# Row stage of a second layer norm: GpSimd's subtraction given to VectorE, ScalarE's rounding for every triple, three buffers

**Trace summary.** How to read it: one execution, slowest core, us unless ns; L and a number is a source line. 1 busy time by engine, 2 the same in 40 slices (tenths; PEclk the granted TensorE clock), 3 DMA queues, 4 the chain that set the end, 5 groups by cost and what they waited for, 6 DMA issues and landing times.

```text
span 1091.6 us, 27590 instructions
## 1 busy us (share of the span) xinstructions
PE 909.3 (83%) x8357; PEld 776.8 (71%) x8358; DVE 704.3 (65%) x1913; ACT 353.7 (32%) x680; POOL 496.8 (46%) x390
## 2 busy tenths in 40 slices
PE   6887867935513189999999999999999999999995
PEld 4664537934502178888888888888888888888884
DVE  8916894699689956666565757565655555565642
ACT  1102434635610043434343434232333333232321
POOL 5773440015400126565655556554546454545543
PEclk9996997965655589999999999999999999999998
DMA  6660034063390036565655555434444443444442
GB/s 183 182 158 1 1 68 88 3 228 122 128 227 8 9 91 133 111 130 114 131 116 127 118 127 108 83 65 80 71 78 68 78 75 71 73 72 78 69 67 29
DMA packets 128656, 102.89 MB, mean 94 GB/s; under 512 B 84219, under 2 KB 116354, under 8 KB 128226
## 3 DMA queue, kind: packets, MB, share of 16 engines
q0 software_dynamic: 26448, 39.21, 20.8%
q1 hardware_dynamic: 78460, 47.49, 17.6%
q10 hardware_dynamic: 23704, 15.65, 5.0%
HBM read 48.86 MB, written 32.49 MB: 75 GB/s over the span
## 4 chain that ended last, share of the span: by engine, by line
PE 66%; DVE 18%; DMA 5%; issue 4%; POOL 4%; ACT 1%; DVEq 1%; SPq 0%; POOLq 0%; ACTq 0%
PE PS L1290 11%; PE PS L1291 10%; PE PS L1292 10%; PE PS L1306 10%; PE PS L1305 10%; PE PS L1307 10%; DMA arena<-in_table,idx 4%; PE PS L1224 3%; DVE arena L1018 2%; DVE arena L904 2%; DVE arena L1017 2%; DVE stats L798 1%; POOL arena L393 1%; DVE stats_all L870 1%; DVE arena L808 1%
## 5 line engine op out<-in xcount | busy, mean ns | idle before, releaser
L476 POOL DMA_INDIRECT out_rows<-arena,sid x128 | 237.0, 1852 | 292.4 <-DVE arena L1108 254.8
L632 ACT ACTIVATE arena<-PS,b_sb 128x256 f32<-128x256 f32 x512 | 215.0, 471 | 436.8 <-PE PS L1292 432.9
L1290 PE MATMUL PS<-arena 128*128 128x256 f16 x1024 | 280.5, 274 | 32.2 <-DMA arena<-arena 18.9
L1291 PE MATMUL PS<-arena 128*128 128x256 f16 x1024 | 280.3, 274 | 0.0
L1292 PE MATMUL PS<-arena 128*128 128x256 f16 x1024 | 280.2, 274 | 0.0
L1306 PE MATMUL PS<-arena 128*128 x1024 | 279.1, 273 | 0.0
L1307 PE MATMUL PS<-arena 128*128 x1024 | 279.1, 273 | 0.0
L1305 PE MATMUL PS<-arena 128*128 x1024 | 279.1, 273 | 0.0
L1100 DVE SCALAR_TENSOR_TENSOR arena<-PS,arena 128x512 f32<-128x512 f32 x64 | 44.3, 691 | 245.0 <-issue 234.2
L462 POOL DMA_INDIRECT arena<-rows,sid x128 | 137.7, 1076 | 126.8 <-DVEq L1056 85.0
L1087 DVE TENSOR_TENSOR arena<-arena 128x512 f16<-128x512 f32 x256 | 177.7, 694 | 8.8
(11 more groups left out here) (222 smaller groups left out, 982.8 us busy)
## 6 DMA issues: line engine op xcount, KB each, us to landing
ring_arena<-in_wts SPq DMA_DIRECT2D x28, 512.0 KB, 3.8
out_rows<-arena ACTq DMA_DIRECT2D x1, 7296.0 KB, 24.5
ring_arena<-in_xP SPq DMA_DIRECT2D x18, 384.0 KB, 3.8
arena<-arena SPq DMA_DIRECT2D x4, 1024.0 KB, 13.5
rows<-arena ACTq DMA_DIRECT2D x1, 3840.0 KB, 14.1
rows<-arena ACTq DMA_DIRECT2D x1, 2304.0 KB, 10.2
arena<-in_wts SPq DMA_DIRECT2D x4, 512.0 KB, 5.7
arena<-rows,sid POOLq DMA_INDIRECT x128, 2.8
```

Source lines behind the costliest of these rows:

```text
L476: pool.indirect_dma_start(out, bass.IndirectOffsetOnAxis(ap=sid[:, c:c + 1], axis=0), ys[k % 2][:, D * u:D * (u + 1)], None, compute_op=AL ...
L632: nc.scalar.activation(hg[q][:, 256 * c:256 * (c + 1)], bank(2 + q, 256, 256 * c), ACT.Gelu, bias=b1_sb[:, bass.ds(e * FCH + (2 * q + c), 1)],
L1290: t.matmul(dst, hi, xhi[s][:, 256 * c:256 * (c + 1)], start=c == 0, stop=False)
L1291: t.matmul(dst, hi, xlo[s][:, 256 * c:256 * (c + 1)], start=False, stop=False)
```

**Timings so far.**

| what | value |
|---|---|
| time, median of 3 runs (lowest, highest) | 1089.6 us (1089.44, 1090.23) |
| profiled execution: its time, its span | 1093.42 us, 1091.6 us |
| TensorE busy (matmuls) | 909.3 us, 83% of the span |
| VectorE busy | 704.3 us, 65% |
| ScalarE busy | 353.7 us, 32% |
| GpSimd busy | 496.8 us, 46% |
| chain that ended last | TensorE 66%, VectorE 18%, DMA 5%, GpSimd 4%, ScalarE 1% |
| on it: scaling L904, GpSimd L449 | 2%, 1% |
| row stage in the timeline | first scaling at 234.62 us; last copy from PSUM begins at 293.51 us |

**Computes.**

```python
h = h + _L0_attn_ref(_layernorm(h, axis=-1), ...)
h = h + _L0_ffn_ref(_layernorm(h, axis=-1), ...)

# _layernorm
    return (x - m) / jnp.sqrt(v + eps)
# _L0_ffn_ref
    gate = jax.nn.softmax(flat_x @ w_gate.T, axis=-1)
    topk_scores, topk_idx = jax.lax.top_k(gate, TOP_K)
    h = jax.nn.gelu(jnp.einsum('td,edh->teh', flat_x, W1) + b1, approximate=False)
    y = jnp.einsum('teh,ehd->ted', h, W2) + b2
```

**Change tried.** The row stage leaves GpSimd. VectorE scales every triple and then does the subtraction of the triple before it (`rows_low`), ScalarE rounds every triple, and there are three buffers instead of two for the scaled rows, for the transposes in PSUM and for their copies; TensorE transposes two triples ahead of the gate product instead of one. The f32 buffers move to the start of the arena.

```diff
--- before.py
+++ after.py
@@ -210,9 +210,9 @@
-        xT_sb = [A16[:, 6 * 4096 + 1536 * s:6 * 4096 + 1536 * (s + 1)] for s in range(2)]
+        x64 = [A[:, 768 * s:768 * (s + 1)] for s in range(3)]
+        xT_sb = [A16[:, 2 * 768 * (s + 3):2 * 768 * (s + 4)] for s in range(3)]
         XT = 7 * 2048
-        x64 = [A[:, XT + 768 * s:XT + 768 * (s + 1)] for s in range(2)]
         GE = TILES * E
         assert XT + 4 * GE <= OH and 3 * GE <= 2048
         g_log, g_ex, sel1, sel2 = [A[:, XT + GE * n:XT + GE * (n + 1)] for n in range(4)]
@@ -277,7 +277,7 @@
             patch_done h_patch kf_zero kf_ready kfT_psum kfT_ready toep_done toep_ready s4_step ca_ready s10_step
             idx_ready masks_ready e_ready eT_psum eT_ready text_done h_text lnp_step xn_ready text_step
             conv_done silu_done h1_ready early_stats ln2_step var2_ready std2_ready
-            rstd2_ready x64_ready xhi_ready xhi_dve row_ready
+            rstd2_ready x64_ready xhi_ready row_ready
             xT_psum xT_ready gate_done rows_dumped cw_ready cw_dumped
             exp_in exp_out wg_step wg_ready gate_step sel_ready ranks_done lo_split
             hots_ready hot_used
@@ -444,12 +444,6 @@
             inv_std(TRIPLES - 1, 0, "t")
-            for k in range(TRIPLES2):
-                pool.wait_ge(S["xhi_dve" if k % 2 else "xhi_ready"], k // 2 + 1)
-                nc.gpsimd.tensor_tensor(X16[:, 3 * k:3 * k + 3, 1, :], x64[k % 2].rearrange("p (s d) -> p s d", d=D),
-                                        X16[:, 3 * k:3 * k + 3, 0, :], ALU.subtract).then_inc(S["row_ready"], 1)
             def gather(k):
                 if k >= 2:
@@ -567,18 +561,16 @@
             def gate_copy(k):
                 act.wait_ge(S["xT_psum"], k + 1)
-                if k >= 2:
-                    act.wait_ge(S["gate_done"], k - 1)
-                s = k % 2
+                if k >= 3:
+                    act.wait_ge(S["gate_done"], k - 2)
+                s = k % 3
                 nc.scalar.activation(xT_sb[s], PS16[:, 2048 * s:2048 * s + 1536], ACT.Copy).then_inc(S["xT_ready"], 1)
             def rows_high(k):
-                if k % 2:
-                    return
                 act.wait_ge(S["x64_ready"], k + 1)
-                nc.scalar.activation(X16[:, 3 * k:3 * k + 3, 0, :], x64[k % 2].rearrange("p (s d) -> p s d", d=D), ACT.Copy)\
+                nc.scalar.activation(X16[:, 3 * k:3 * k + 3, 0, :], x64[k % 3].rearrange("p (s d) -> p s d", d=D), ACT.Copy)\
                     .then_inc(S["xhi_ready"], 1)
             rows3 = rows[0:TOKENS, 0:D].rearrange("(j p) d -> p j d", p=P)
@@ -896,18 +888,21 @@
                 v.tensor_scalar(part, part, XSCALE, None, ALU.mult).then_inc(S["rstd2_ready"], 1)
                 dve.wait_ge(S["rstd2_ready"], 2 * g + 2)
                 for k in range(BOUNDS[g] // 3, BOUNDS[g + 1] // 3):
-                    if k >= 2:
-                        dve.wait_ge(S["row_ready"], k - 1)
+                    if k >= 3:
+                        dve.wait_ge(S["row_ready"], k - 2)
                     for s in range(3):
                         j = 3 * k + s
-                        last = v.tensor_scalar(x64[k % 2][:, D * s:D * (s + 1)], H3[:, j, :], mv2[:, 2 * j:2 * j + 1],
+                        last = v.tensor_scalar(x64[k % 3][:, D * s:D * (s + 1)], H3[:, j, :], mv2[:, 2 * j:2 * j + 1],
                                                std2[:, j:j + 1], ALU.subtract, ALU.mult)
                     last.then_inc(S["x64_ready"], 1)
-                    if k % 2:
-                        dve.wait_ge(S["x64_ready"], k + 1)
-                        v.tensor_copy(X16[:, 3 * k:3 * k + 3, 0, :], x64[1].rearrange("p (s d) -> p s d", d=D))\
-                            .then_inc(S["xhi_dve"], 1)
+                    if k:
+                        rows_low(k - 1)
+            def rows_low(k):
+                dve.wait_ge(S["xhi_ready"], k + 1)
+                v.tensor_tensor(X16[:, 3 * k:3 * k + 3, 1, :], x64[k % 3].rearrange("p (s d) -> p s d", d=D),
+                                X16[:, 3 * k:3 * k + 3, 0, :], ALU.subtract).then_inc(S["row_ready"], 1)
             dve.wait_ge(S["early_stats"], TILES)
             group_stats(0)
@@ -916,6 +911,7 @@
             group_stats(2)
             group_rows(1)
             group_rows(2)
+            rows_low(TRIPLES2 - 1)
             def j3(a):
@@ -1228,10 +1224,13 @@
             def turn_rows(k):
                 pe.wait_ge(S["row_ready"], k + 1)
+                if k >= 3:
+                    pe.wait_ge(S["xT_ready"], k - 2)
                 for s in range(3):
                     for w in range(2):
                         for c in range(2):
-                            o = 2048 * (k % 2) + P * (4 * s + 2 * w + c)
+                            o = 2048 * (k % 3) + P * (4 * s + 2 * w + c)
                             last = t.transpose(PS16[:, o:o + P], X16[:, 3 * k + s, w, P * c:P * (c + 1)], ident16[:, :])
                 last.then_inc(S["xT_psum"], 1)
@@ -1241,7 +1240,7 @@
                     dst = bank(7, E, (3 * k + s) * E)
                     for c in range(2):
                         o = P * (4 * s + c)
-                        hi, lo = xT_sb[k % 2][:, o:o + P], xT_sb[k % 2][:, o + 2 * P:o + 3 * P]
+                        hi, lo = xT_sb[k % 3][:, o:o + P], xT_sb[k % 3][:, o + 2 * P:o + 3 * P]
                         t.matmul(dst, hi, wg_hi[:, E * c:E * (c + 1)], start=c == 0, stop=False)
                         t.matmul(dst, hi, wg_lo[:, E * c:E * (c + 1)], start=False, stop=False)
                         last = t.matmul(dst, lo, wg_hi[:, E * c:E * (c + 1)], start=False, stop=c == 1)
@@ -1250,9 +1249,10 @@
             pe.wait_ge(S["wg_ready"], 1)
             pe.wait_ge(S["silu_done"], 32)
             turn_rows(0)
+            turn_rows(1)
             for k in range(TRIPLES2):
-                if k + 1 < TRIPLES2:
-                    turn_rows(k + 1)
+                if k + 2 < TRIPLES2:
+                    turn_rows(k + 2)
                 gate(k)
             pe.wait_ge(S["sel_ready"], 1)
```

**Outcome.** Run time went down by 0.78%.

| | before | changed |
|---|---|---|
| time, median of 4 runs each (lowest, highest) | 1089.91 us (1089.44, 1091.6) | 1081.77 us (1080.62, 1082.64) |
| ratio, 95% interval | 1 | 0.9922 [0.9905, 0.9939] |
| profiled execution: its time, its span | 1093.42, 1091.6 us | 1080.62, 1078.8 us |
| first scaling begins, last copy from PSUM ends | 234.62, 294.96 us | 232.70, 282.88 us |
| row stage (the difference of the two) | 60.3 us | 50.2 us |

The change saved 8.1 us. The row stage of the two profiles differs by 10.2 us (60.34 - 50.18), what comes behind it by 0.7. The 1.9 us by which the stage starts earlier are not the change's: nothing ahead of the stage differs, and over the eight kernels profiled in this study the stage began between 232.5 and 234.6 us, the kernels with GpSimd in it at either end.

What follows compares the result with a forecast made beforehand. The prediction took ScalarE to become the row stage's limit, at 2.1 instead of 2.5 us a triple. Savings of 6.4, some 1.3 and 0.7 us made 8.4 us, so 1081.2 us, range 1079.0 to 1085.5.

Steps and rivals of the forecast that it cites:

- What set the pace before: Row stage before the change: a three-engine loop, two triples about 5.0 us, some 1.3 us of VectorE's 2.37 us scaling held up.
- The third buffers: Row stage after: the closed loop of round, subtract, transpose, copy is 4.6 us over three triples and doesn't bind.
- The limit after: Row stage after: ScalarE becomes the limit at 2.1 us a triple instead of 2.5, 0.75 rounding plus 1.35 copy.
- VectorE's new subtraction: VectorE in the row stage: one subtraction per triple, cast-sized at 0.95 us, so VectorE needs about 2.0 us a triple.
- The sum, first term: Ahead of the last statistics: third triple, held up by GpSimd before, lets them start some 1.3 us earlier.
- The tail: End of the row stage: the last subtraction takes 0.95 us instead of 1.65, saving 0.7 us.
- The middle: Sixteen triples following the last statistics: each 0.4 us shorter, 6.4 us together.
- Off the critical path: Behind the row stage: whole saving counts, softmax and ranking wait for the last gate product; row dump hides behind ranking.
- The prediction's way to the slow side: Row stage: three engines within 0.1 us of 2.1 block one another, 2.8 us a triple, about 1094 us; chance of slower 0.03.
- the prediction's two other terms: Row stage's start and end: statistics some 1.3 us earlier, and 0.7 us from the shorter last subtraction.

**Why the prediction came out.**

The prediction said 1081.2 us, 8.4 us saved; measured were 1081.77 and 8.1. Its steps:

- **What set the pace before.** It read a loop over three engines in which some 1.3 us of VectorE's scaling was a hold-up by GpSimd's second subtraction. That stands, and was shown: with GpSimd subtractions on unrelated data put beside the changed kernel, single scalings went from 0.41 to 1.73 us, a triple from 2.06 to 3.16 us, and the kernel rose by some 19 us. In the kernel before, GpSimd's two subtractions (3.25 us) and VectorE's scalings outside them (1.75) together fill the 5.0 us of two triples.
- **The main cause of the measured gain** is two parts together: the subtraction leaves GpSimd, which ends that exclusion, and ScalarE takes over the rounding of odd triples, which keeps VectorE from being the next limit. With the subtraction moved alone the kernel gained 1.9 us (ratio 0.9983), with the rounding moved alone 1.2 us (0.9989), with both and only two buffers 8.8 us (0.9919). Two triples took 5.0 us before, 4.9, 5.13 and 4.13 us in these three.
- **The third buffers.** The prediction only said that their loop doesn't bind. Neither does the loop of two: with two buffers of each kind, transposes one triple ahead and everything else as changed, a triple takes 2.07 us, the stage 0.9 us more, and the whole kernel showed no difference (0.9919 against 0.9922).
- **The limit after.** ScalarE at 2.1 us a triple was forecast, 0.75 for the rounding and 1.35 for the copy; it is 2.06, 0.73 and 1.33, without a gap in 31 us. VectorE's new subtraction, taken as a cast of 0.95 us, took 0.95 to 0.96; but VectorE's next instruction starts before that time is over, so its work is 1.84 us a triple (0.97 and 0.87 from start to start) and not the 2.0 that were added up.
- **The sum, first term: the earlier start of the third group's statistics,** forecast 1.3 us: from the first scaling to the fourth triple's it was 14.20 us and is 12.94, so 1.26. The hold-up that went there is 1.30 us (third triple's scaling to VectorE's next start: 2.27 and 0.97); two subtractions that VectorE took on (1.74) and a cast with a wait that it lost (1.63) nearly cancel, which the prediction hadn't added up.
- **The tail,** forecast 0.7 us for the shorter last subtraction: from the last rounding to the end of the last copy it was 5.66 us and is 4.97, so 0.69. The size was right, but the subtraction isn't enough: with it on VectorE and the transposes only one triple ahead, the tail took 5.77 us, as TensorE did a gate product before the last transposes.
- **The middle was mis-sized:** forecast 16 x 0.4 = 6.4 us, measured 8.2 (from the fourth triple's scaling to the last rounding, 40.48 us before and 32.27 after). The fourteen triples behind the fifth one's rounding went from 2.50 to 2.06 us each, 6.1 us where 14 x 0.4 = 5.6 were forecast. The term that was left out is the third group's scale factors (64 over the standard deviation of each token): VectorE computes them between two triples, and in the kernel before that made one pair of triples 6.15 us instead of 5.00, as VectorE stood in the loop; in the changed kernel ScalarE runs on past it. That is 1.15 us, less 0.2 that ScalarE's own square root for them now costs (2.28 us between two roundings instead of 2.06). The two triples ahead of these gave 1.2 us instead of 0.8: from the fourth scaling to the fifth triple's rounding 4.37 us before, 3.17 after.
- **So the total was met in part by luck.** The stage of the two profiles gives 10.2 us, the sum 8.4, and the timed runs 8.1, with an interval of 6.6 to 10.4 us that holds both. In five of the seven kernels measured against the one before, the timed difference follows that of the stage within 0.5 us, so the true gain may lie nearer 9 than 8; that stays open.
- **Off the critical path.** Softmax and ranking came earlier by what the stage saved, and the row dumps hid as forecast: 796.6 us follow the stage before, 795.9 after. The prediction's way to the slow side, three engines near 2.1 us blocking one another up to 2.8 us a triple, didn't come: VectorE and TensorE wait a little in each triple, and ScalarE doesn't wait from the second group's first rounding to the end of the stage. (Its 1094 us count sixteen triples at 0.3 us more each; with the prediction's two other terms, 2.0 us off, they would be 1092.4.)

The pair of rows behind the left-out term, ScalarE's timeline of the kernel before (two roundings, 6.15 us apart, the second with 2.64 us of idle time ahead instead of 1.47):

```profile
263.17 0.84 ACT L581 ACTIVATE arena<-arena 128x768 f16<-128x768 f32 x1 [1.47 <-DVE arena L904]
...
269.32 0.84 ACT L581 ACTIVATE arena<-arena 128x768 f16<-128x768 f32 x1 [2.64 <-DVE arena L904]
```

Between them, in the chain of waits, stand the scale factors and the scaling of the odd triple:

```profile
263.13 0.26 DVE std_all L893
263.63 2.39 DVE arena L904 x3
```

VectorE's own work for the factors is 0.58 us (263.05 to 263.63). It cost 1.15 because it also moved the odd triple's scaling, which otherwise runs while GpSimd rests, into GpSimd's subtraction: 2.39 us instead of 1.06.

**What to carry to other kernels.**

When two engines exclude each other, moving one's work to the other pays only as far as the receiver has room: look at once for what the receiver can give away, since each half alone may bring next to nothing (0.2% and 0.1% here, 0.8% together). Look at the least, median and most time of one instruction: an operation whose median was 0.40 us and whose longest was 1.73 us was held up inside itself, and no list of waits showed it. And a small serial step, such as a group's scale factors, costs its full time when its engine is in the limiting loop (0.6 us with VectorE full, 1.15 in the kernel before, where it also shifted a scaling into GpSimd's subtraction), and VectorE's 0.6 us cost nothing once ScalarE was the limit.

**What the runs showed of the hardware.**

- GpSimd's subtraction held up VectorE's scaling (0.40 to 1.73 us) but not VectorE's cast, which took 0.95 us beside GpSimd as alone. Against VectorE's own subtraction of two tensors the one that started later was held: GpSimd's took 2.22 us instead of 1.64, and the one VectorE subtraction that began inside GpSimd's took 2.28 us instead of 0.95. The Trainium skill, page "SBUF — State Buffer", section "Who interferes with whom", says that the two engines share a port pair as an exclusive lock, which VectorE needs in a two-port mode or with two inputs in SBUF, and that the later one blocks fully. The traces agree that the later one is held up whole, for the scaling and for the subtraction; whether the scaling (one tensor and two values per partition) ran in a two-port mode no run here shows. That the cast went free is a measurement of this kernel, whose cause wasn't tested.
- A VectorE instruction that waits for the one just ahead of it on the same engine starts 0.11 us later than one that waits for an older one: 0.98 instead of 0.87 us from the subtraction's start to the next scaling, and 1.09 instead of 0.97 us from three scalings' start to the cast or subtraction behind them. The Trainium skill, page "VectorE: DVE Perf Modes", section "The DRAIN you can't avoid", reports eight copies in a row that took the same time with and without a semaphore after each. Here they differ, and the measurement decides: in the kernel with the subtraction moved alone two such waits account for the difference between its 4.90 us for two triples and the 4.66 with a third buffer.
- ScalarE's recorded durations grew while its pace didn't: 0.84 to 0.95 us for the rounding in one unbroken stretch, with starts 2.06 us apart throughout. For a full engine, the distance between starts is the cost.
